# Attention-weight splits placed at a quad's end, and two buffers for the stored block of the ramp

### Which function is being tuned?

```python
xn = _layernorm(x, axis=-1)
# attention: q, k, v, g from xn @ Wq, Wk, Wv, Wg; gated scan over tokens; then @ Wo
# FFN:
h = jax.nn.relu(jnp.einsum('bsd,dw->bsw', xn, w1) + b1)   # 1024 -> 4096
y = jnp.einsum('bsw,wd->bsd', h, w2) + b2                 # 4096 -> 1024
return x + attention(xn) + y
```

### What was edited?

Three things move. ACT's high part of an attention-weight piece moves from the beginning of a quad (behind `c1`) to its end (behind `hi_sums`), and the piece handled in a quad is one further on, so that quads 4 to 27 carry them. `hl12` gets a second buffer, at the place of `a_S3`, and a semaphore for each; ACT waits for the old store only ahead of the block that writes it. The two stores of a pair are issued by SyncE (SP) between its loads of x rather than by POOL.

```diff
-    hl12 = put(134, "a_hl12", [128, 2, 512], BF16)
+    hl12 = [put(kb, f"a_hl12_{i}", [128, 2, 512], BF16) for i, kb in enumerate((134, 176.5))]
...
-    s_hlst = sem("b12_out")
+    s_hlst = [sem(f"b12_out{i}") for i in range(2)]
...                              # VectorE, x_operands(cp)
-            if cp > 0:
-                v.wait_ge(s_hlst, 32 * cp)
-            lo(2, f12, hl12[:, 1, :], hl12[:, 0, :])
+            if cp > 1:
+                v.wait_ge(s_hlst[cp % 2], 32 * (cp // 2))
+            lo(2, f12, hl12[cp % 2][:, 1, :], hl12[cp % 2][:, 0, :])
...                              # ScalarE, x_blocks(cp)
-            if cp > 0:
-                sc.wait_ge(s_hlst, 32 * cp)
-            for z, dst in enumerate((flat(X[:, 0, 0, jj]), flat(X[:, 1, 0, jj]), hl12[:, 0, :],
+            for z, dst in enumerate((flat(X[:, 0, 0, jj]), flat(X[:, 1, 0, jj]), hl12[cp % 2][:, 0, :],
                                      flat(X[:, 2, 0, jj]))):
                 sc.wait_ge(s_ev, 4 * cp + z + 1)
+                if z == 2 and cp > 1:
+                    sc.wait_ge(s_hlst[cp % 2], 32 * (cp // 2))
                 act(dst, lnf[cp % 2][z][:], AF.Copy).then_inc(s_bh, 1)
...                              # ScalarE, the quads
             cu3(q)
             if q + 1 < NQ:
                 c1(q + 1)
-            if PQ < q <= PQ + NA:
-                prep_hi(q - PQ - 1)
             sc.wait_ge(s_d22, q + 1)
             act(piece(q, 4), rows4(b22[q % 2][:]), AF.Relu).then_inc(s_h22, 1)
...
             hi_sums(q)
+            if PQ <= q < PQ + NA:
+                prep_hi(q - PQ)
...                              # GpSimd
-        def store_b12(cp):
-            p, jj = cp // JC, cp % JC
-            j1 = 8 * p + JC + jj
-            gp.wait_ge(s_bl, 4 * cp + 3)
-            for z, dst in enumerate((xnh_d, xnl_d)):
-                gp.dma_start(out=flat(dst[:, j1, 0:4, :]), in_=hl12[:, z, :]).then_inc(s_hlst, 16)
...
             if q == PQ - 1:
                 gp.wait_ge(s_tr, 8 * JC)
                 prep_load(0)
-            elif PQ < q <= PQ + NA:
-                prep(q - PQ - 1)
-                if q - PQ < NA:
-                    prep_load(q - PQ)
+            elif PQ <= q < PQ + NA:
+                prep(q - PQ)
+                if q - PQ + 1 < NA:
+                    prep_load(q - PQ + 1)
...                              # SyncE
+        def store_b12(cp):
+            p, jj = cp // JC, cp % JC
+            j1 = 8 * p + JC + jj
+            sy.wait_ge(s_bl, 4 * cp + 3)
+            for z, dst in enumerate((xnh_d, xnl_d)):
+                sy.dma_start(out=flat(dst[:, j1, 0:4, :]), in_=hl12[cp % 2][:, z, :]).then_inc(s_hlst[cp % 2], 16)
...
-        for n in range(6, 16):
-            load_x(n)
-        load_w1(1)
+        for cp in range(2 * JC):
+            if cp < 5:
+                load_x(2 * cp + 6)
+                load_x(2 * cp + 7)
+            store_b12(cp)
+            if cp == 4:
+                load_w1(1)
```

More of the change, by code:

```diff
@@ L1050, in scalar_prog @@
         sc.wait_ge(s_Tlp, 4 * JC)
-        sc.wait_ge(s_hlst, 64 * JC)
+        for i in range(2):
+            sc.wait_ge(s_hlst[i], 32 * JC)
         sc.wait_ge(s_tr, 8 * JC)
@@ L1341, in gpsimd_prog @@
             x_operands(cp)
-            store_b12(cp)
         gp.wait_ge(s_Tl, 2 * JC)
@@ L1346, in gpsimd_prog @@
             x_operands(cp)
-            store_b12(cp)
         store_x(1)
-        gp.wait_ge(s_hlst, 64 * JC)
         for q in range(NQ):
@@ L1585, in sync_prog @@
             sy.wait_ge(s_hst2[p], 16 * NW)
-        sy.wait_ge(s_hlst, 64 * JC)
+        for i in range(2):
+            sy.wait_ge(s_hlst[i], 32 * JC)
         sy.wait_ge(s_vl, 7 * NW)
```

### What does the profiler show before the change?

The page is one execution under the profiler, slowest core; times in us unless marked ns, Lnnn a source line. Parts: engine busy times, 40 slices in busy tenths (PEclk is TensorE's granted clock), DMA queues, the critical chain, the costliest instruction groups (busy, mean ns, idle before and its releaser), DMA issues.

```text
span 3297.0 us, 41629 instructions; the slowest of 8 cores (3251.0 to 3297.0 us)
## 1 busy us (share of the span) xinstructions
PE 2962.7 (90%) x13056; PEld 1368.4 (42%) x13056; DVE 1602.7 (49%) x2260; ACT 919.5 (28%) x2000; POOL 643.5 (20%) x621
## 2 busy tenths in 40 slices
PE   2597878777879999999899999999999999999997
PEld 1243333333324444444444444444444444444443
DVE  6575554555676666663343334433433344333433
ACT  4443333343412121200222222222222222222222
POOL 5533333333464544511000000000000000000000
PEclk7799988898889999999999999999999999999999
DMA  3344445344568888848211333133313321342101
GB/s 119 118 139 130 137 123 155 112 137 137 165 218 219 231 224 229 229 133 257 77 57 46 111 120 107 47 103 103 103 58 122 103 96 50 104 134 96 54 30 52
DMA packets 156131, 410.89 MB, mean 125 GB/s; under 512 B 13216, under 2 KB 62368, under 8 KB 151824
## 3 DMA queue, kind: packets, MB, share of 16 engines
q1 hardware_dynamic: 127632, 310.43, 29.9%
q0 software_dynamic: 28288, 97.80, 10.3%
HBM read 292.64 MB, written 115.34 MB: 124 GB/s over the span
## 4 chain that ended last, share of the span: by engine, by line
PE 63%; DMA 11%; DVE 9%; issue 6%; ACT 5%; POOL 4%; SPq 1%; DVEq 0%; ACTq 0%; POOLq 0%
PE pb L474 6%; PE pb L472 6%; PE pb L473 6%; PE pb L407 5%; PE pb L410 5%; PE pb L409 5%; DMA b_h<-h_d 3%; PE pb L501 3%; PE pb L503 3%; PE pb L502 3%; DVE k_e L799 3%; PE pb L459 3%; PE pb L460 3%; PE pb L461 3%; PE pb L542 3%
## 5 line engine op out<-in xcount | busy, mean ns | idle before, releaser
L369 PE MATMUL pb<-a_xc,a_w1c 128*128 128x512 bf16 x896 | 360.7, 403 | 183.3 <-ACT a_b L896 131.6
L799 DVE RECIPROCAL k_e<-k_e 128x512 f32<-128x512 f32 x64 | 214.6, 3353 | 416.1 <-ACT k_e L896 416.1
L752 DVE TENSOR_TENSOR f_acc<-pb,f_acc 128x512 f32<-128x512 f32 x448 | 303.3, 689 | 221.8 <-PE pb L410 209.2
L407 PE MATMUL pb<-b_w2c,b_h 128*128 128x512 bf16 x896 | 342.9, 383 | 33.0 <-DVE f_acc L752 19.5
L372 PE MATMUL pb<-a_xc,a_w1c 128*128 128x512 bf16 x896 | 359.7, 401 | 0.0
L374 PE MATMUL pb<-a_xc,a_w1c 128*128 128x512 bf16 x896 | 358.0, 400 | 0.0
L409 PE MATMUL pb<-b_w2c,b_h 128*128 128x512 bf16 x896 | 342.6, 382 | 0.0
L410 PE MATMUL pb<-b_w2c,b_h 128*128 128x512 bf16 x896 | 342.6, 382 | 0.0
L1447 POOL DMA_DIRECT2D out<-f_acc x16 | 8.5, 532 | 1686.6 <-DVE f_acc L841 1686.6
L369 PEld LDWEIGHTS pb<-a_xc,a_w1c 128*128 128x128 bf16 x896 | 91.7, 102 | 311.5 <-issue 219.2
L873 DVE SCALAR_TENSOR_TENSOR st_S<-st_S,k_alast,pb 128x512 f32<-128x512 f32 x128 | 94.2, 746 | 230.3 <-PE pb L549 224.8
(11 more groups left out here) (218 smaller groups left out, 4943.1 us busy)
## 6 DMA issues: line engine op xcount, KB each, us to landing
b_h<-h_d SPq DMA_DIRECT2D x64, 896.0 KB, 7.8
h_d<-a_h SPq DMA_DIRECT2D x32, 1280.0 KB, 8.7
a_w1f<-w_l SPq DMA_DIRECT2D x16, 1024.0 KB, 6.0
h_d<-a_h SPq DMA_DIRECT2D x32, 512.0 KB, 6.1
b_w2f<-w_l SPq DMA_DIRECT2D x16, 1024.0 KB, 13.0
w_wvh<-wv_hi SPq DMA_DIRECT2D x32, 512.0 KB, 8.6
w_wvl<-wv_lo SPq DMA_DIRECT2D x32, 512.0 KB, 9.3
w_wgh<-wg_hi SPq DMA_DIRECT2D x32, 512.0 KB, 10.0
```

The source lines that it names most:

```text
L369: te.matmul(bank[:], W[:, i - 1, 0, k, :], X[:, i - 1, 0, :, k, :], start=(i in (1, 2, 5) and k == 0), stop=False, skip_group_check=True)
L407: te.matmul(bank[:], hh, W[:, i - 1, 0, :], start=(i in (1, 2, 5) and z == 0), stop=False, skip_group_check=True)
L752: v.tensor_tensor(out=acc[j][:, dsl], in0=b_bank(n, i)[:], in1=acc[j][:, dsl], op=ALU.add).then_inc(s_add, 1)
L799: v.reciprocal(e[:], e[:]).then_inc(s_sig3, 1)
```

### What were the times without the change?

| | |
|---|---|
| median of 3 runs | 3291.57 us (3282.62 to 3542.01) |
| profiled execution | 3299.09 us; span of the slowest core 3297.0 us |
| spans of the eight cores | 3251.0 to 3297.0 us |
| busy share over the span | PE 90%, PEld 42%, DVE 49%, ACT 28%, POOL 20% |
| granted TensorE clock, mean per core | 0.96 to 0.97 of full |
| ACT's waits for the loads of prepared pieces, 350 to 1150 us, four kinds of tile `a_plh` | 77.2, 42.5, 22.0 and 19.2 us |
| the same, tile `a_plf` (pieces of Wo) | 41.5 us |
| PE's waits at line 369 for ACT, same stretch | 112.7 us |

### What happened to the run time?

The kernel now needs 4.4% less time.

| | before | after |
|---|---|---|
| median | 3291.78 us (4 runs) | 3147.51 us (4 runs) |
| ratio, 95% interval | 1 | 0.9561 (0.9523 to 0.9598) |
| profiled execution, span of the slowest core | 3299.09 us, 3297.0 us | 3146.09 us, 3144.1 us |
| spans of the eight cores | 3251.0 to 3297.0 us | 3118.7 to 3144.1 us |
| granted TensorE clock, mean per core | 0.96 to 0.97 | 0.97 to 0.98 |

A forecast was written before the change was run, and what follows sets the result against it. The prediction took the quads between about 250 and 900 us to be bound by ScalarE's order, not TensorE. It summed 3291.6 - 163 (quads) - 20 (ramp) to about 3109 us, range 3070 to 3170.

The forecast's parts named there:

- the quads' term: Quads with weight pieces: more time for the load to land cuts 25.9 to 18.8 us, about 163 us over 23 quads.
- the loop of load, high part, low part and issues: New limit in the quads: one piece's chain takes 16.7 us, 11 us of it the load, against TensorE's 18.0 us.
- The ramp: Stage before the quads: the second buffer removes most of ScalarE's 37.6 us wait for the store, counted as 20 us.
- the intervals' term: Quads with weight pieces: 7.1 us less each over 23 quads, about 163 us.

The follow-up runs named there:

- the quads' half of the change alone: Kernel before with only the quads changed: ScalarE makes the high part at the quad's end, quads 4 to 27 carry the pieces; ratio 0.9701.
- the ramp's change alone: Kernel before with only the ramp changed: two buffers for the stored block, its stores on SyncE, quads as before; ratio 0.9934.

### Why was the prediction right, and which of its terms were off?

**The quads waited for a load, and the wait was hidden.** Predicted were 3109 us, 183 us less than before: 163 us in the quads and 20 us in the ramp. Measured were 3147.5 us, 144 us less. The main cause of the 144 us is that the load of each prepared piece of attention weights got most of a quad to land. In the kernel before, GpSimd issued it at a quad's end and ScalarE wanted it at the next one's beginning; in the quad that was read ScalarE stood ready 1.7 us before the load was even issued. It waited 202.7 us on 19 loads and 41.5 us more for the four pieces of Wo (slowest core), and everything behind it, TensorE too, stood. In the changed kernel the same waits are 9.7 us. The interval between two pieces fell from 25.4 to 19.4 us (medians of the cores), and 23 intervals make 138.7 us. That it is the load, and not the high part's place on ScalarE, is shown by a kernel that left ScalarE's order as it was and only let GpSimd make the low part, issue its stores and issue the next load at the head of the quad: 19.2 us an interval, ratio 0.9644, and 5.4 us of waits for loads.

**Idle time that also cost clock.** The prediction said that the matmuls behind a stall start on the lower clock, and it reckoned the new quads at the full one. The windows show it: the granted clock from 300 to 400 us went from 0.90 to 1.00, and from 500 to 600 us from 0.88 to 1.00. The Trainium skill, "TensorE: Matmul & The Clock Gate", Part 1, has two states, half rate after idling and full rate when busy; the trace agrees for the stalls: in the changed kernel, behind an idle stretch of 2.6 us that ended at 489.45 us, matmuls of 0.63 us start 0.43 us apart from 490.5 to 493.5 us, and before and after that matmuls of 0.38 us start 0.22 us apart. Idleness is not the only thing that goes with a lower clock here. With the quads' half of the change alone, two cores had a granted clock of 0.81 from 200 to 300 us while TensorE was busy for all of it, and ran 382 and 383 matmuls where the others ran 463.

**The size of the quads' term.** Predicted were 7.1 us over 23 intervals, 163 us, from 25.9 to 18.8 us. On the core that was read, the slowest, it was 26.1 to 19.4 us, about 154 us; on the median core it was 138.7 us. What holds the interval above TensorE's 18.0 us was put down to the loop of load, high part, low part and issues, 16.7 us with 11 us of it for the load (the one read had landed in 9.6 us), and the load was given a whole quad to land. Both parts of this were off. In the short quads of 15.8 us the load has only some 11.3 us, since it leaves 4.5 us after a high part. And the loop is not what holds most intervals. On the slowest core it held three of the 23 intervals: there the load took 13.7, 15.0 and 14.4 us to land (the median was 9.7 us), and with the 4.5 us that makes the 18.3, 19.5 and 19.0 us measured. ScalarE's waits for loads of the pieces come to 9.7 us in all, of 33 us by which the 23 intervals exceed 18.0 us each. Four things are seen beside the loop. The median interval was 24.7 us for the last pair of pieces, where ScalarE on the slowest core waited 7.8 us for a load of w1; the landing of these loads had gone from 6.0 to 11.9 us (medians of 16) under the denser traffic. Two of the short quads with pieces of Wo, which have one more pass of 1.1 us on ScalarE, took 18.7 us in place of 15.8 us, and the long one between them 22.2 us in place of 21.0 us; that the pass is the reason is not tested. GpSimd's order, low part ahead of the sums for w1, cost some 0.3 to 0.4 us a quad, by one execution of a kernel that put two of the sums first. And evenly running pairs take 36.8 us, 18.4 us a quad, which is nearly the bound.

**The ramp.** Counted were 20 us for the second buffer. The first piece comes 22.0 us earlier, and the ramp's change alone gave a ratio of 0.9934 (0.9885 to 0.9983), about 22 us. A chunk pair took 13.0 us in place of 15.8 us. The reasoning was right too, and the size was a rounded guess that came out well. ScalarE's waits for the store, 37.6 us and another 13.7 us just before the quads, are gone, but the chain through VectorE and GpSimd stays: GpSimd still waits 28.7 us for VectorE's sums (42.5 us before), and ScalarE 13.7 us for GpSimd's last operand. Whether the second buffer or the move of the stores to SyncE gave the gain was not separated.

**What was taken as unchanged and was not.** The prediction let the end of the quads, the second FFN stage and the attention keep their length. The attention did, within 2 us. The last quads became 7.5 us and the second stage 15.8 us longer (medians of the cores), together 23 us. With the intervals' term, 24 us smaller than predicted on the median core, this is why 183 us were summed and 139 us measured between the median spans, 144 us by the slowest core. The loss in the second stage goes with the faster quads and not with the ramp: the stage took 635.0, 625.8 and 628.7 us with the quads' half alone, with GpSimd's part and the load earlier, and in the changed kernel, the three whose quads wait no longer, 623.1 us in the one that also moved the sums, and 612.9 and 611.8 us in the two with slow quads, the kernel before and the one with the ramp's half alone. Windows of core 0 in that stage, 150 to 350 us after its beginning, of the kernel before and of the changed one:

```profile
1047.40:1147.40 100.00, 100.00 (x465) 45.37 (x464) 68.39 (x98) 23.91 (x32) 54.44 (x55) 1.00 0.84 233
1147.40:1247.40 100.00, 100.00 (x465) 45.32 (x464) 62.78 (x93) 25.14 (x34) 52.42 (x52) 1.00 0.81 240
```

```profile
887.00:987.00 100.00, 96.61 (x446) 43.22 (x445) 66.66 (x96) 22.86 (x31) 49.39 (x50) 1.00 0.86 213
987.00:1087.00 100.00, 94.95 (x422) 41.93 (x421) 55.38 (x83) 23.01 (x31) 45.82 (x45) 0.95 0.90 218
```

Before, TensorE ran without a gap at the full clock, 930 matmuls in 200 us; afterwards it was idle for 8.4 us of the 200, its clock dipped to 0.95, and it ran 868. Its waits there end on loads of the hidden layer (5.6 us) and on a split of w2 (2.8 us). Core 0 is a clear case and not the rule: in the same stretch the eight cores were idle for 0 to 5.7 us before and for 2.3 to 15.0 us afterwards, and the slowest core for 5.7 and 5.5 us.

Over the whole stage (medians of the cores) the idle time went from 26.1 to 35.7 us and the granted clock from 0.980 to 0.970. With GpSimd's part and the load earlier the idle time was 27.5 us, hardly more than before, and the clock 0.958, and the stage was still 12.8 us longer. So two things go with the longer stage, a feed that comes late more often and a lower clock, in shares that differ from kernel to kernel. The lower clock sits on some cores only: in the first 100 us of the stage cores 6 and 7 of the changed kernel had 0.76 where the others had 0.85 to 0.88, with no more idle time (22 us) than they. On the slowest core it began in the quads, where the clock was 0.81 from 680 to 741 us with TensorE busy for 59.9 of the 61 us; its last quads became 12.6 us longer.

Why the feed comes late and why those cores ran slower is open. The cores now enter the stage within 13 us of each other (729.2 to 741.9 us) where it was 28 us (876.3 to 904.6 us), so that their heaviest traffic could fall together. No run separates that, and one speaks against it as the whole cause: with the quads' half alone the eight entered within 34 us (two of them about 30 us behind the other six) and the stage was the longest, 635.0 us.

### What carries over to other kernels?

Where an in-order engine waits for a load, ask where in the loop the load is issued as well as where it is wanted: moving either one, so that most of an iteration lies between, gave the same 6 us an iteration here. Then set the shortest iteration against the slowest load, not the average against the typical: here 11.3 us stood against up to 15.0 us. Read the pace of a stage over a whole period of its pattern before calling its longer member a loss. And when a stage is made denser, count the stage behind it again: 23 us of the 161 us won up to the last piece were given back in the last quads and in the second stage.

### What did the runs show of the hardware?

VectorE's pass at line 639 takes 0.69 us (median of 32) and took 3.21 us beside two sums of GpSimd, in the changed kernel (start us, us, engine, line, operation; first VectorE, then GpSimd):

```profile
470.21 3.21 DVE L639 SCALAR_TENSOR_TENSOR a_h<-a_b,a_h 128x512 bf16<-128x512 f32 x1 [0.88 <-ACT a_h L896]
473.34 1.28 DVE L624 TENSOR_TENSOR a_w1c<-a_w1f,a_w1c 128x512 bf16<-128x512 f32 x2
```

```profile
470.36 1.28 POOL L1265 TENSOR_TENSOR a_ws<-a_w1f 128x512 f32<-128x512 f32 x1
471.59 1.27 POOL L1266 TENSOR_TENSOR a_w1f<-a_w1f 128x512 f32<-128x512 f32 x1
```

It ended within 0.6 us of the second sum's end. The Trainium skill, "SBUF — State Buffer", section "SBUF: two separate sides", says that the two engines hold a common port pair exclusively, for a whole instruction, and that the other one blocks; the trace agrees on the blocking, though here VectorE lost to two instructions in a row, and it is shown as started 0.15 us ahead of the first of them. So what GpSimd does at that moment can stretch VectorE's work here.

Transfers landed more slowly in the denser quads, and not all by the same factor (slowest core, medians from issue to landing): the stores of the high part took 3.3 us before and 8.0 us after, the loads of w1 6.0 and 11.9 us, the loads of the pieces only 8.9 and 9.7 us.
